# Forming the four per-chunk sums of v ahead of the attention chunks instead of one chunk ahead

## The edit

All four `emit_vsum` calls of a super-chunk stand ahead of the first `emit_p1`, in place of one after each `emit_p1`; every chunk's A·V product waits for all four. `emit_vsum` itself is the same, so that the third and the fourth call still wait, on the PE queue, for the DMAs of the first and the second, whose row of A1T or A2T they write again.

```diff
+        for cc in range(4):
+            emit_vsum(cc)
+        vm_ready_cc = {cc: vm_latest[0] for cc in range(4)}
         nl0 = emit_p1(0)
-        vm_ready_cc = {0: emit_vsum(0)}
         fl0 = emit_lse_bounce(0, nl0)
...
         for cc in range(4):
             if cc + 1 < 4:
                 nl = emit_p1(cc + 1)
-                vm_ready_cc[cc + 1] = emit_vsum(cc + 1)
             vm_ready = vm_ready_cc[cc]
```

## The program it belongs to

```python
s_intra = jnp.einsum('bhctd,bhcsd->bhcts', q, k) * scale
intra = jnp.einsum('bhcts,bhcsd->bhctd', softmax(s_intra), v)
k_means = k.mean(axis=3)
v_means = v.mean(axis=3)
s_inter = jnp.einsum('bhctd,bhjd->bhctj', q, k_means) * scale
s_inter = jnp.where(causal[None, None, :, None, :], s_inter, -jnp.inf)
inter = jnp.einsum('bhctj,bhjd->bhctd', softmax(s_inter), v_means)
out = (intra + inter)...          # then wo, bo
P = xn @ U1;  H = gelu(P @ V1 + b1);  Q = H @ U2;  ffn = Q @ V2 + b2
x + attn + ffn
```

## The kernel as it stood

| what | us |
|---|---|
| median of 2 runs (lowest, highest) | 3638.51 (3601.82, 3675.21) |
| the profiled execution | 3604.07 |
| its span on the slowest core | 3602.5 |
| PE busy | 2438.5 (68%) |
| ScalarE (ACT) busy | 1190.1 (33%) |
| VectorE (DVE) busy | 1056.8 (29%) |
| GpSimd (POOL) busy | 302.6 (8%) |
| mean granted TensorE clock, dies 0 and 1 | 0.779, 0.780 of full |

### Its profile

The page is one execution under the profiler, slowest core; times in us unless marked ns, Lnnn a source line. Parts: engine busy times, 40 slices in busy tenths (PEclk is TensorE's granted clock), DMA queues, the critical chain, the costliest instruction groups (busy, mean ns, idle before and its releaser), DMA issues.

```text
span 3602.5 us, 41127 instructions; the slowest of 8 cores (3585.9 to 3602.5 us)
## 1 busy us (share of the span) xinstructions
PE 2438.5 (68%) x14243; PEld 1138.5 (32%) x14403; DVE 1056.8 (29%) x2444; ACT 1190.1 (33%) x2080; POOL 302.6 (8%) x558
## 2 busy tenths in 40 slices
PE   1267858576785767768576775757668576775767
PEld 0223333232332323333232333323333232333323
DVE  2432241413214132331413224141331513224131
ACT  0016143241513325143241613325152241614324
POOL 1101010100101001010100101000010100101010
PEclk9986959678695877859687695977859687695978
DMA  7400101000010100101000010100101000010000
GB/s 117 84 1 2 47 3 47 2 18 31 3 47 3 47 1 8 41 2 47 2 20 29 2 47 3 47 2 8 41 2 47 2 28 21 2 47 3 24 2 25
DMA packets 45429, 86.05 MB, mean 24 GB/s; under 512 B 17292, under 2 KB 24108, under 8 KB 44972
## 3 DMA queue, kind: packets, MB, share of 16 engines
q1 hardware_dynamic: 18348, 67.24, 5.1%
q0 software_dynamic: 26880, 16.18, 3.3%
HBM read 62.03 MB, written 34.60 MB: 27 GB/s over the span
## 4 chain that ended last, share of the span: by engine, by line
PE 54%; DVE 19%; issue 8%; ACT 8%; DMA 3%; POOL 2%; DVEq 1%; ACTq 0%; POOLq 0%
PE B L424 13%; PE B L876 7%; PE B L906 7%; PE B L443 6%; PE B L852 6%; DVE kcol L473 4%; DVE z L560 4%; PE B L811 3%; DVE km_fm L478 2%; ACT v_tm L356 2%; DVE out_st L930 2%; DVE stats L337 2%; PE B L757 2%; PE B L916 2%; PE B L693 1%
## 5 line engine op out<-in xcount | busy, mean ns | idle before, releaser
L876 PE MATMUL B<-H_rot,U 128*128 128x512 bf16 x1008 | 317.1, 399 | 135.9 <-ACT H_rot L860 134.0
L860 ACT ACTIVATE H_rot<-B,b_f 128x512 bf16<-128x512 f32 x512 | 348.2, 687 | 116.3 <-PE B L852 116.2
L906 PE MATMUL B<-woT,attn_fm 128*128 128x512 bf16 x992 | 238.4, 379 | 140.5 <-DVE out_st L930 114.6
L433 ACT ACTIVATE q_fm<-B,bq_eff 128x512 bf16<-128x512 f32 x128 | 88.0, 688 | 730.5 <-PE B L424 730.5
L852 PE MATMUL B<-P_fm,V 128*128 128x512 bf16 x992 | 322.0, 412 | 6.2 <-issue 5.3
L457 DVE CAST v_tm<-B 128x512 bf16<-128x512 f32 x128 | 88.6, 692 | 678.5 <-PE B L451 678.5
L424 PE MATMUL B<-xn_fm,wqT 128*128 128x512 bf16 x992 | 253.9, 417 | 35.5 <-DVE xn_fm L408 32.3
L626 PE MATMUL B<-identity,neglse 128*32 128x128 f32 x64 | 23.8, 372 | 374.2 <-DVE neglse L618 374.2
L545 PE MATMUL B<-k_fm,q_fm 64*128 64x128 bf16 x1024 | 116.3, 284 | 197.9 <-DVE km_fm L478 197.9
L510 POOL DMA_DIRECT2D vm_cm<-A1T x32 | 16.4, 513 | 2725.9 <-ACT A1T L505 2555.9
L443 PE MATMUL B<-wvT,xn_fm 128*128 128x512 bf16 x1008 | 242.2, 380 | 0.8
(11 more groups left out here) (104 smaller groups left out, 3232.7 us busy)
## 6 DMA issues: line engine op xcount, KB each, us to landing
x_buf<-L_attn_hidden_states SPq DMA_DIRECT2D x16, 2048.0 KB, 10.4
out<-out_st SPq DMA_DIRECT2D x64, 512.0 KB, 2.6
V<-L_ffn_V POOLq DMA_DIRECT2D x1, 2048.0 KB, 24.4
U<-L_ffn_U POOLq DMA_DIRECT2D x1, 2048.0 KB, 41.0
H_rot<-L_attn_wq POOLq DMA_DIRECT2D x8, 256.0 KB, 4.1
H_rot<-L_attn_wk POOLq DMA_DIRECT2D x8, 256.0 KB, 4.1
H_rot<-L_attn_wv POOLq DMA_DIRECT2D x8, 256.0 KB, 3.7
H_rot<-L_attn_wo POOLq DMA_DIRECT2D x8, 256.0 KB, 3.8
```

Of the source, the lines that this page charges most:

```text
L860: pm.do("s", (lambda bk=bk, g=g: lambda e: e.activation(H_rot[:, (g % 4) * 512:(g % 4) * 512 + 512], B[bk][:], AF.Gelu_apprx_tanh, bias=b1 ...
L876: pm.do("t", (lambda gq=gq, rc=rc: lambda e: e.matmul(B[6 + rc][:], U2[:, gq * 256 + rc * 128:gq * 256 + rc * 128 + 128], H_rot[:, (gq % 4 ...
L906: e.matmul(B[bk][:], attn_fm[:, ec * 512 + st * 128: ec * 512 + st * 128 + 128], woT[:, ec * 1024 + half * 512: ec * 1024 + half * 512 + 512],
```

## Measured

The kernel now needs 2.1% less time.

| | before | after |
|---|---|---|
| median of all runs, us | 3628.64 (10 runs) | 3539.03 (11 runs) |
| after over before, undisturbed runs | | 0.9793, 95% interval 0.9752 to 0.9834 |
| attention, from the v projection to the first gelu, us a super-chunk (cores 4 to 7) | 100.6 | 96.4 |

Both medians contain executions in which the chip granted some cores less clock; the ratio leaves these out, and without them the time lay between 3601.8 and 3610.3 us before and between 3532.5 and 3560.3 us after, mostly under 3541. The kernel became about 2.1% faster: of some 3607 us that is 75 us (60 to 89 by the interval), where 55 were forecast. The interval reaches to either side of 2%.

The account below looks back on a forecast made before the run. Attention was taken as bound by a chain hopping between engines, with PE waiting on the exponentials; 1.39 + 1.39 + 0.65 = 3.4 us per super-chunk, times 16 = 55 us, takes 3603 to 3548 us, range 3520 to 3585.

Parts of the forecast that it names:

- The main cause: Attention, chunks 0 to 2: pass 2's first exponential awaits the next chunk's sum of v; PE thereby waits 66.9 us in all.
- The sums were free: Between v projection and pass 1's first reduction: four sums in sequence, 18 us, end inside VectorE's 28 us and cost nothing.
- the strongest way to a slower kernel: Four sums chained by shared rows delay chunk 0's pass 1; 5 us a super-chunk would give 3630 us; over 2% slower: 0.03.
- The term for chunks 0 and 1: Attention, PE's wait ahead of L701 goes and L701 follows without a gap: 1.39 us gained in each of the two chunks.
- The term for chunk 2: Chunk 3's pass 2 waits for the DRAM bounce, which gains only DMA issues no longer ahead of it: some 0.65 us.
- a gain over 2%: Whole kernel under 3531 us: needs chunk 2's full gain and more besides; chance 0.22.
- A higher clock: In attention, an example of the extra needed beside chunk 2's full gain for under 3531 us; that case's chance 0.22.

## Afterwards

### Why the prediction was right, and where its sum was off

**The main cause was named rightly.** The forecast of 3548 us, in a range from 3520 to 3585, stands against 3539. It said that pass 2's first exponential waited, ready otherwise, until the next chunk's sum of v had been copied, issued and landed, because that sum was staged in a row of the tile that the exponential overwrites. Measured, the first exponential moved from 3.3 us after the next chunk's logarithms were negated to 0.45 us ahead of that, and from there to the copies of the chunk's A·V product chunks 0 and 1 took 6.70 us in place of 8.7. With the order of the kernel before but the sums staged in rows of their own, and the wait dropped, the kernel ran at 0.983 of before with every matmul, copy and DMA in its old place; with the sums moved but a wait for two useless DMAs of 2 KB put in, it went back to 0.993 from 0.979. So 60 of some 75 us came from the wait alone; for the moving of the work as such at most the 15 us between 0.979 and 0.983 are left, where the intervals of the two ratios meet, and in the attention stretch the two kernels differ by 0.43 us a super-chunk, 7 us, of which 0.39 us lie in chunk 3, whose row of logarithms is sent off later. The Trainium skill, page DMA: Bandwidth & Descriptors, section Anatomy of one DMA — SWDGE (gpsimd) path, states a fixed cost of about 2.0 us for a DMA issued by GpSimd, nearly whatever its size; the trace has less here, 1.5 us from the start of the issue to the landing in the median for these 2 KB, and up to 2.9.

**The sums were free, as forecast.** After the v projection VectorE needs 27.16 us until the first reduction of pass 1, the same before and after. GpSimd is through with the last of their DMA issues 1.2 us before pass 1 begins, so the chain through their shared rows, the strongest way to a slower kernel, cost nothing.

**The term for chunks 0 and 1 was too small: 1.39 us forecast, 2.0 measured.** The forecast took the idle time of PE ahead of L701, the matmul that waits for the bank of the first exponential, and let L701 follow its predecessor L693 "without a gap". But L701 (4 rows) and L693 (2 rows) stand on different rows of the array: without the wait they started in the same 0.01 us and both took 0.60 us. The Trainium skill, page TensorE: Matmul & The Clock Gate, section Part 3: Packing small matmuls, says that matmuls of few rows on distinct row groups run concurrently; the trace agrees. From the start of L693 to that of L714, which follows both, 2.44 us became 0.53 in the chunk read; with the slower of the DMAs counted in, a chunk gained 2.0 us on average. With both matmuls put on the same rows in chunks 0 and 2 only, L701 started 0.40 us after L693, these two chunks took 0.42 us longer each, and chunk 1 took no longer. So 0.42 us of the 2.0 come from running side by side, and with the two one after the other the wait was worth 8.69 - 7.12 = 1.57 us. That is still 0.18 us over the 1.39: on the same rows L701 starts 0.20 us ahead of the end of the 0.60 us that the profile gives L693, and the idle time is counted from that end. This last step is worked out from these numbers and was not tested. That the two run side by side could be read before the change, from the trace of the kernel before at a place where L701 had nothing to wait for:

```profile
2001.88 0.60 PE L693 MATMUL B<-H_rot,ones 2*128 2x512 bf16 x1
2001.89 0.60 PE L701 MATMUL B<-Q_fm,sel 4*128 4x512 bf16 x1
```

**The term for chunk 2 was too large: 0.65 us forecast, 0.22 measured.** That chunk 3 would wait for the bounce of its row of logarithms through DRAM was right: chunk 2 gained its 2 us, and the pause from its end to chunk 3's first exponential grew from 0.87 to 2.62 us. With that wait taken from both kernels, by letting chunk 3 use chunk 1's rows and leaving out its own, they lay 2.8% apart, not 2.1%. What was wrong is the 0.65 us by which the bounce itself was to begin earlier. The forecast let GpSimd issue at once when the row was written. Here are chunk 3's row (L634), its issue (L641) and the matmul that waits (L693), in the timelines of before and then of after:

```profile
2020.11 0.28 DVE L634 TENSOR_TENSOR rows_cd<-B,rows_cd 32x128 bf16<-32x128 f32 x1
...
2021.18 0.52 POOL L641 DMA_DIRECT2D lse_scr<-rows_cd  x1
...
2027.71 0.58 PE L693 MATMUL B<-H_rot,ones 2*128 2x512 bf16 x1 [1.00 <-DMA Q_fm<-lse_scr]
```

```profile
2004.36 0.28 DVE L634 TENSOR_TENSOR rows_cd<-B,rows_cd 32x128 bf16<-32x128 f32 x1
...
2005.24 0.52 POOL L641 DMA_DIRECT2D lse_scr<-rows_cd  x1 [7.35 <-PE B L693]
...
2011.92 0.58 PE L693 MATMUL B<-H_rot,ones 2*128 2x512 bf16 x1 [2.86 <-DMA Q_fm<-lse_scr]
```

From the row's end to the issue there were 0.79 us with two DMAs issued in between, and 0.60 us with GpSimd idle (over the 16 super-chunks 0.79 and 0.61). The profile puts the idle time before the issue down to PE's L693, because the issue also waits on a count of PE; that count was reached with the A·V product of chunk 1, long before, and it is the row that came last. So even with GpSimd idle some 0.6 us pass from the end of the row to the issue, and only 0.19 us were to be had.

**The sum.** 1.99 + 2.05 + 0.22 = 4.26 us a super-chunk, 68 us, in place of 1.39 + 1.39 + 0.65 = 3.4 us, 55 us. That the forecast came within 9 us of the measured median is in part luck: the two wrong terms partly cancelled. It also held that a gain over 2% needs chunk 2 to gain in full and more besides; the measured 2.1% (1.7 to 2.5) lies at that border without it, as chunks 0 and 1 gained more than was forecast. A higher clock, named as a possible extra, is not needed for it: in attention, from 1998 to 2012 us before and from 1986 to 2000 us after, the granted clock is 0.50 in both, the lower of its two levels, and the two-row matmul of 512 columns takes 0.60 us in both.

### What to carry to other kernels

A small transfer that is staged in a tile which the next step overwrites turns into a wait of that step for the whole round trip of the DMA; look for an engine that is ready and whose idle time ends with a DMA whose data it doesn't read. Give such a row a place of its own or form it in a stretch where another engine holds the chain, and do the sum to the next wait in line: here every chunk but the last gained 2 us, and the third lost it again to its successor's bounce. When a wait is taken from a matmul, ask not only how long PE was idle but whether the matmul can then run beside its neighbour.

### What the runs showed of the hardware that was not expected

Two matmuls of 2 and 4 rows and 512 columns, on partitions 0 and 1 beside 64 to 67 or on 32 and 33 beside 0 to 3, started within 0.01 us of each other and took 0.60 us each; on partitions 0 and 1 and 0 to 3 the second started 0.40 us after the first (granted clock 0.50 throughout). GpSimd, idle, took about 0.6 us from the end of the instruction it waits for to the start of a DMA issue: 0.56 and 0.60 us after VectorE's row of logarithms in chunks 0 and 3 after the change, and 0.62 us after ScalarE's logarithms in the run with the wait put back.
